# A graph network on one core: TensorE increments its semaphore once per chunk of seven node columns in the search for first edges

## The edit

TensorE's increment of `s_found` moves out of the loop over columns: it stands behind the last matmul of the seventh column. VectorE waits once for each chunk in place of once for each column. `s_read`, by which TensorE learns that a bank has been read, still counts columns.

```diff
@@ find_rows (TensorE)
                     for k in range(SEARCH_TILES):
                         mm = pe.matmul(found[c][:, 0:SEARCH + 1], below[0:SP, buf, k, c * P:(c + 1) * P], rises[0:SP, k],
                                        start=k == 0, stop=k == SEARCH_TILES - 1)
-                    mm.then_inc(s_found, 1)
+                mm.then_inc(s_found, 1)
@@ find_edge (VectorE)
             def find_edge(h, buf):
+                dve.wait_ge(s_found, h * 2 + (buf + 1))
                 for c in range(CH):
-                    dve.wait_ge(s_found, h * (2 * CH) + (buf * CH + c + 1))
                     find_edge_in(found[c], first[:, ds(h * (2 * CH) + (buf * CH + c), 1)], buf, c)
                     dve.sem_inc(s_read, 1)
```

## The computation

```python
def _cgconv(x, src, dst, attr, Wf, bf, Ws, bs):
    z = jnp.concatenate([x[dst], x[src], attr], axis=-1)
    m = jax.nn.sigmoid(z @ Wf + bf) * jax.nn.softplus(z @ Ws + bs)
    agg = jax.ops.segment_sum(m, dst, num_segments=N)
    return agg + x
...
_o = jnp.argsort(dst, stable=True)
src = src[_o]
dst = dst[_o]
```

## The kernel as it stood

| what | value |
|---|---|
| median time | 7845.13 us |
| the profiled execution's own time | 7848.98 us |
| its span in the trace | 7847.1 us |
| TensorE matmul busy | 5550.0 us (71%) |
| VectorE busy | 4523.9 us (58%) |
| ScalarE busy | 3030.4 us (39%) |
| GpSimd busy | 4992.0 us (64%) |
| mean granted TensorE clock | 0.814 |
| matmuls of the search (L754), busy | 173.8 + 86.8 + 44.5 us |

### Profiler output for the unedited kernel

The page is one execution under the profiler, slowest core; times in us unless marked ns, Lnnn a source line. Parts: engine busy times, 40 slices in busy tenths (PEclk is TensorE's granted clock), DMA queues, the critical chain, the costliest instruction groups (busy, mean ns, idle before and its releaser), DMA issues. The chain is left out here.

```text
span 7847.1 us, 104995 instructions
## 1 busy us (share of the span) xinstructions
PE 5550.0 (71%) x23193; PEld 3473.5 (44%) x23194; DVE 4523.9 (58%) x10844; ACT 3030.4 (39%) x5743; POOL 4992.0 (64%) x5210
## 2 busy tenths in 40 slices
PE   8788888888802887878888524445554555599997
PEld 4344444444401444444444223223332233499997
DVE  4466666666632444444444356666665566577777
ACT  0044444444411444444444311111111111499997
POOL 5777777777757777777777666777777777400000
PEclk9888988888855888888888757876677666799998
DMA  9144444444412444444444312222222222122221
GB/s 364 46 129 133 132 136 133 135 133 134 129 29 75 123 123 123 120 117 123 123 120 123 79 31 72 65 67 65 65 65 67 66 65 65 50 61 62 61 62 52
DMA packets 625554, 769.28 MB, mean 98 GB/s; under 512 B 174701, under 2 KB 370924, under 8 KB 625212
## 3 DMA queue, kind: packets, MB, share of 16 engines
q1 hardware_dynamic: 436986, 480.15, 20.8%
q0 software_dynamic: 166304, 173.04, 10.8%
q10 hardware_dynamic: 22178, 115.26, 3.6%
HBM read 471.62 MB, written 296.29 MB: 98 GB/s over the span
## 5 line engine op out<-in xcount | busy, mean ns | idle before, releaser
L718 POOL DMA_INDIRECT rows_by_src_bucket<-arena,put_idx x1568 | 1526.9, 974 | 495.5 <-issue 476.0
L666 POOL DMA_INDIRECT G<-h_rows,src_idx x1568 | 1480.9, 944 | 477.7 <-issue 477.4
L666 POOL DMA_INDIRECT G<-in_x,src_idx x1421 | 1344.7, 946 | 433.0 <-issue 426.6
L788 PE MATMUL ps_gv<-arena,w_src 128*128 128x512 f32 x1568 | 953.2, 741 | 0.0
L785 PE MATMUL ps_gv<-attr,w_attr 65*128 65x512 f32 x1568 | 933.4, 727 | 0.0
L970 ACT COPY arena<-ps_out 128x512 f32<-128x512 f32 x392 | 229.9, 586 | 1805.6 <-PE ps_out L798 1789.5
L857 PE MATMUL ps_two<-ident,xd_t 128*128 128x128 f32 x784 | 211.3, 421 | 921.0 <-ACT arena L1020 921.0
L1285 DVE TENSOR_SCALAR arena<-ps_gv 128x512 f32<-128x512 f32 x392 | 267.0, 681 | 1002.4 <-PE ps_gv L791 1002.3
L1221 DVE TENSOR_TENSOR_SCAN xd_t<-same,xd_t,ps_two 128x512 f32<-128x512 bf16 x588 | 747.5, 1271 | 105.6 <-PE ps_two L767 64.0
L1018 ACT COPY arena<-ps_two 128x512 f32<-128x512 f32 x196 | 115.6, 590 | 1745.7 <-DMA rows_by_src_bucket<-arena,put_idx 1695.1
L791 PE MATMUL ps_gv<-xd_t,w_dst 128*128 128x512 f32 x1568 | 777.7, 620 | 0.0
(11 more groups left out here) (262 smaller groups left out, 10498.4 us busy)
## 6 DMA issues: line engine op xcount, KB each, us to landing
inj<-first_edge_rows SPq DMA_DIRECT2D x588, 256.0 KB, 3.4
running_sums<-arena SPq DMA_DIRECT2D x392, 256.0 KB
same<-same_dst SPq DMA_DIRECT2D x1176, 64.0 KB
rows_by_src_bucket<-zeros ACTq DMA_DIRECT2D x98, 636.5 KB
first_edge_rows<-zeros ACTq DMA_DIRECT2D x56, 896.0 KB, 5.5
attr<-in_attr_t SPq DMA_DIRECT2D x392, 128.0 KB, 3.4
G<-h_rows,src_idx POOLq DMA_INDIRECT x1568
rows_by_src_bucket<-arena,put_idx POOLq DMA_INDIRECT x1568, 2.2
```

Of the source, the lines that this page charges most:

```text
L666: pool.indirect_dma_start(out_, None, table_in, bass.IndirectOffsetOnAxis(ap=index, axis=0)).then_inc(s, 16)
L718: pool.indirect_dma_start(bucket_d, bass.IndirectOffsetOnAxis(ap=put_idx[:, buf, k:k + 1], axis=0), put[:, buf, k], None).then_inc(s_added ...
L788: pe.matmul(ps_gv[:, buf % 2, k], w_src[:, layer, k], xs_t[:, buf % 2], start=False, stop=False)
```

## A guess before measuring

The prediction took TensorE to bound the search and GpSimd the first layer. Border stalls of 16 us and last reads of 8.5 us, less slack, leave GpSimd idle 8 us: 7845.1 + 8 = 7853 us, range 7847 to 7859.

## Timing with the edit

New time over old: 1.0015, so close to no change.

The changed kernel takes 7860.41 us (median of 35 executions, 7855.15 to 7863.77). The kernel before, timed beside it on the same chip, takes 7848.89 us (35 executions, 7844.18 to 7853.95), 3.8 us more than its first three had shown. The ratio is 1.0015, with a 95% interval of 1.001 to 1.002: slower by 11.5 us, which is clear of noise and less than 0.2%.

The account below looks back on a forecast made before the run.

Parts of the forecast that it names:

- That the end moves through GpSimd's list: First layer: GpSimd bounds it, 426.6 of 433.0 us idle before its gathers being issue, so delay of its list delays the end.
- A border costs 1.25 us, 16 in all: Search: TensorE stands still at 13 chunk borders for a 0.89 us read, signals and a weight load, 16 us.
- The way to a slower time: Chunk borders: each costs TensorE 2.1 us, indices come 11 us later still, GpSimd idles 19 us, kernel takes 7864 us.
- TensorE's last matmul moves to 349.6 us: End of the search: the border stalls move TensorE's last matmul from 333.3 to about 349.6 us.
- The last seven reads take 8.5 us: Last chunk of the search: VectorE's seven reads follow one another every 1.23 us, 8.5 us.
- GpSimd idles 8 us: Thirteenth chunk's puts: GpSimd is ready at 351.6 us, indices come at about 359.6, so it stands idle 8 us.
- Earlier chunks keep enough slack: Puts before the thirteenth chunk: their later indices were to fall into slack; no size was given.
- The slow puts move behind the search, which frees 4.5 us before the thirteenth chunk: Puts: VectorE's large setup operations move behind the search, freeing some 4.5 us before put 85; slowing returns on later puts and gathers.
- The base: Whole kernel: the time before the change, taken as 7845.1 us, to which 8 us were added.
- Within 0.2%: Whole kernel: the time changes by no more than 0.2% either way, chance 0.91.

## Looking back

### Why the prediction was wrong

The forecast was 7853 us, with a range of 7847 to 7859; the changed kernel took 7860.41, and before beside it 7848.89.

**The main cause of the outcome**, 11.5 us slower, is that in the search for first edges VectorE now starts to read a chunk of seven columns only when the seventh is done. TensorE has seven PSUM banks (the buffers that it writes its results to) for seven columns, so it stands still at each of the 13 borders between chunks until the first bank has been read: 1.3 to 1.4 us each, 18.1 in all. At the end of the search seven reads instead of one stand before the last indices, 6.3 us more. GpSimd, which works through its list in order, then waits for the indices: 12.7 us at the thirteenth of 14 chunks, where it had only its usual gap of 0.3 before. So it is 12.4 us late at its second gather of the first layer, and that layer, which it bounds, gives nothing back beyond the differences of a microsecond or two between traces. What shows it: with an eighth PSUM bank and everything else as changed, the stalls vanish, GpSimd's waits for indices are 0.3 us in all, and it leaves the puts (its 98 scatters of x rows to their first edges) at 376.93 us against 376.36 before and 386.87 to 387.47 with the change; the kernel is then 4.4 us over before with an interval that holds zero (ratio 0.9994 to 1.0012); what those 4.4 us are, if they are anything, no run shows. With the last chunk alone told by column again and the stalls kept, GpSimd waits 5.5 us and starts its second gather at 383.74 us, where it was 378.92 before and 390.72 to 391.32 with the change. So the batched last reads alone do not delay GpSimd, the stalls alone delay it by about 5 us, and both together by 12: there are about 15.6 us of slack before the thirteenth chunk, and the 27.4 us by which its indices come later exceed it by 12. With the eighth bank and the last chunk told by column together the kernel takes 7846.41 us, against 7845.15 before on that chip.

**That the end moves through GpSimd's list: right.** The forecast was that GpSimd bounds the first layer and passes its delay on; it read this from the idle time before the gathers, nearly all of it issue (time in which GpSimd waits for nobody). Some eight extra microseconds at each border, made by reporting the reads once per chunk too, made GpSimd 106.0 us later at the end of the puts and 105.4 us later a layer behind: one for one.

**A border costs 1.25 us, 16 in all: too small.** The forecast counted 0.89 us for one read and the rest for signals and a weight load. A border costs 1.41 (the first three 1.3), and the 13 of them 18.1 in all. The 0.89 us were read off the last column, behind the program's loop; inside the loop the read takes 1.01 us (173.99 to 175.00). The signals took 0.15. The lost overlap of two columns, 0.16, and 0.1 of slower columns behind the border were not in the sum. The way to a slower time that the forecast named, 2.1 us for each border, did not come true.

**TensorE's last matmul moves to 349.6 us: 5 us too early.** It ended at about 354.4 (VectorE's next read starts at 354.45). 1.9 us are the borders, 2.6 a search that began at 37.35 and not 34.77 us, and 0.4 its slower first four columns; the forecast took both as fixed. Two traces of before start at 34.8 and 35.3 us, those with the change at 35.6 to 37.4; by how much that is chance is open.

**The last seven reads take 8.5 us: too long.** They take 7.3, because they follow one another every 1.05 us there, and not every 1.23 as in the middle of the search, where the forecast had read the pace. Without the waits for each column the pace in the loop is 1.16 us (173.99 to 175.16); the last chunk's reads stand behind the loop, and there reads came every 1.05 us even in the kernel that kept its waits by column (340.85 to 341.90).

**GpSimd idles 8 us: this is the step that failed.** The mechanism was right and this term too small. It was the difference of two larger times, the thirteenth chunk's indices at 359.6 and GpSimd ready at 351.6. The second was good: GpSimd had ended the chunk before and was free at about 351.5 us in a second trace of the changed kernel, and at 351.8 in the first. The indices came at 363.35, 3.75 us later than forecast (1.9 of borders, 3.0 of the search's start and first columns, less 1.2 of quicker last reads), so the difference was 12 and not 8. Errors of 4 us in a sum of 360 became half of the effect, since slack takes away a fixed amount and every further microsecond counts in full.

**Earlier chunks keep enough slack: only half right.** In the first trace GpSimd also waited 2.75 us at the twelfth chunk, because it had begun the puts 2.5 us sooner. In the second trace it took that chunk up with its usual gap of 0.30 us. Both came to the same place, since a later wait swallows an earlier lead.

**The slow puts move behind the search, which frees 4.5 us before the thirteenth chunk: right**, and they came back, on later puts and the first gathers: one of 2.25 us at 368.46 us in place of one of 2.24 at 340.76.

**The base.** The sum started from 7845.1 us, the median of three executions. Over 35 it is 7848.9. Of the 7.4 us between forecast and time, 3.8 are this, and 3.5 are the effect (11.5 against 8). Either error alone would have left the time inside the range; it took both to leave it, by 1.4 us.

**Within 0.2%: right**, but the range, 6 us to each side, had little room for the spread of the base, some 5 us each way, beside an error in the effect.

### What to carry to other kernels

A signal may be made coarser only if the buffers allow it: where the consumer waits for a whole batch and the producer has just that batch's worth of buffers, each batch stalls the producer for the consumer's first read, and one more buffer takes that away. An engine that runs ahead of its consumer by 15 us absorbs changes up to there and passes on all that is above; so estimate slack and delay each to the microsecond, and widen the range by the errors of both. The end of a pipeline needs its own look: there the batch is not hidden by later work.

### What the runs showed of the hardware

One increment in place of seven saved TensorE nothing that can be seen: a column takes 3.02 us with either, from its start to the next one's, away from the borders. The Trainium skill (TensorE: Matmul & The Clock Gate, "Why this matters for your kernels") puts the saving at about 26 ns for each increment left out when tiles are packed; no run here shows it, and for the 84 increments left out it would be an estimated 2 us.

The granted clock was not touched by gaps of 1.15 us (1.00 in each 9 us window across a border of the changed kernel). It was by gaps of 7.3 us: 0.65 in the 9 us that hold the gap and 0.78 in the next. TensorE was idle from 152.80 to 160.14 us; in stretches of 2 us the clock stood at 1.00 (2.4 GHz) up to 154 us, at 0.50 (1.2 GHz) from 156 to 164, and at 1.00 again from 166. The 32 matmul records behind the gap took 14.4 to 14.7 in place of 12.35 us, about 2.1 us more for each border.

GpSimd's indirect transfers are slower beside VectorE's large operations. In the changed kernel VectorE, and GpSimd beside it:

```profile
368.07 1.79 DVE L1180 SCALAR_TENSOR_TENSOR arena<-arena 128x1568 f32<-128x1568 f32 x1
```

```profile
366.71 1.45 POOL L684 DMA_INDIRECT first_edge_rows<-X,first_idx  x1 [0.30 <-issue]
368.46 2.25 POOL L684 DMA_INDIRECT first_edge_rows<-X,first_idx  x1 [0.30 <-issue]
371.01 0.97 POOL L684 DMA_INDIRECT first_edge_rows<-X,first_idx  x1 [0.30 <-issue]
```

The put beside the operation takes 2.25 us, the one behind it, with VectorE idle, 0.97. The slow transfers follow these operations wherever they lie: from 338.85 us before, from 366.71 with the change. In the changed kernel the last two of them are the two gathers right behind the puts (1.45 and 1.79 us in place of 0.99 and 0.96), so that part of the slowing moved behind the puts. The Trainium skill (GPSIMD Engine Reference, "Specifications") says that GpSimd shares its SBUF interfaces with VectorE and contends with operations in a 2-port mode or with two SBUF inputs. The trace agrees: the operation above has two inputs from SBUF, and the put beside it takes 2.25 us. Puts beside the operations with one input (0.98 us each) take 1.34 and 1.72 us; whether those ran in a 2-port mode no run shows.
